# Spreading the layer-norm and int8 work of finished token chunks over single steps of an attention kernel

**Profiler page.** One profiled execution on the slowest core, in us unless ns is written; L12 is line 12 of the kernel. 1 busy time (PEld: TensorE's weight loads), 2 busy tenths in 40 slices (PEclk: granted clock), 3 DMA queues, 4 the chain that ended last, 5 costly groups with the idle time before them and its releaser, 6 DMA issues.

```text
span 1042.6 us, 35502 instructions
## 1 busy us (share of the span) xinstructions
PE 950.5 (91%) x15412; PEld 471.0 (45%) x15412; DVE 800.3 (77%) x1067; ACT 720.2 (69%) x1502; POOL 273.1 (26%) x447
## 2 busy tenths in 40 slices
PE   8899999999999999999999999899988999888872
PEld 5555545444544554455444454444444444333331
DVE  4588888887888787879877898688867898436457
ACT  3434367887878788878777776777676776787811
POOL 4333432102201211120213131423023220425414
PEclk9999999999999999999999999999999999999965
DMA  5556430003200320033003220213013310032501
GB/s 171 163 174 195 146 101 11 8 3 75 69 9 2 89 55 9 15 93 96 14 5 99 54 78 3 80 48 102 8 33 84 88 31 2 19 85 69 147 11 41
DMA packets 71840, 67.38 MB, mean 65 GB/s; under 512 B 15112, under 2 KB 65608, under 8 KB 71684
## 3 DMA queue, kind: packets, MB, share of 16 engines
q1 hardware_dynamic: 71684, 65.10, 22.6%
HBM read 43.25 MB, written 21.35 MB: 62 GB/s over the span
## 4 chain that ended last, share of the span: by engine, by line
PE 63%; DVE 19%; ACT 10%; issue 3%; POOL 2%; DMA 1%; SPq 0%; POOLq 0%; DVEq 0%; ACTq 0%
PE ps_acc L696 17%; PE ps_max L652 16%; PE ps_score L652 15%; DVE block_max L991 13%; ACT PR L922 9%; PE ps_score L575 4%; PE ps_score L582 2%; PE ps_max L650 2%; PE ps_score L767 2%; PE ps_max L670 1%; PE ps_max L767 1%; ACT accS L912 1%; PE ps_max L817 1%; DVE stats L1092 1%; DVE end_slots L1102 1%
## 5 line engine op out<-in xcount | busy, mean ns | idle before, releaser
L991 DVE TENSOR_REDUCE block_max<-ps_max 128x2 f32<-128x1024 f32 (+3 forms) x640 | 652.1, 1059 | 142.5 <-PE ps_max L652 75.8
L922 ACT ACTIVATE PR<-ps_score 128x512 f32<-128x512 f32 (+3 forms) x1280 | 618.6, 542 | 169.2 <-PE ps_score L652 150.6
L652 PE MATMUL ps_score<-QS,KS 99*32 99x512 bf16 (+3 forms) x5120 | 420.5, 349 | 33.2 <-ACT PR L922 27.4
L652 PE MATMUL ps_max<-KS,QS 96*32 96x512 bf16 (+3 forms) x4544 | 327.7, 349 | 18.2 <-DVE block_max L991 16.1
L696 PE MATMUL ps_acc<-PR,VG 128*32 128x512 f32 (+3 forms) x2560 | 297.8, 533 | 0.0
L652 PEld LDWEIGHTS ps_score<-QS,KS 99*32 99x32 bf16 x5120 | 152.1, 95 | 233.7 <-ACT PR L922 135.7
L652 PEld LDWEIGHTS ps_max<-KS,QS 96*32 96x32 bf16 x4544 | 125.3, 96 | 158.7 <-DVE block_max L991 81.8
L1209 POOL TENSOR_SCALAR_AFFINE_SELECT PR<-PR 128x512 f32<-128x512 f32 x128 | 81.7, 639 | 253.7 <-ACT PR L922 253.6
L670 PE MATMUL ps_max<-mask_q,ident_b 128*32 128x128 bf16 (+3 forms) x1808 | 96.6, 200 | 0.0
L696 PEld LDWEIGHTS ps_acc<-PR,VG 128*32 128x32 f32 x2560 | 79.6, 110 | 30.0 <-issue 1.1
L1217 POOL CAST max_parts<-neg_max 16x128 bf16<-16x128 f32 (+1 forms) x30 | 8.6, 287 | 220.9 <-ACT neg_max L907 219.5
(11 more groups left out here) (115 smaller groups left out, 529.2 us busy)
## 6 DMA issues: line engine op xcount, KB each, us to landing
QS<-qparts SPq DMA_DIRECT2D x192, 64.0 KB, 2.3
KS<-kparts SPq DMA_DIRECT2D x192, 64.0 KB, 2.4
qparts<-end_slots SPq DMA_DIRECT2D x16, 384.0 KB, 3.8
kparts<-end_slots SPq DMA_DIRECT2D x16, 384.0 KB, 3.1
PR<-in_L_attn_x SPq DMA_DIRECT2D x8, 512.0 KB, 4.5
heads_out<-accS SPq DMA_DIRECT2D x124, 32.0 KB
end_slots<-in_L_attn_x SPq DMA_DIRECT2D x6, 512.0 KB, 8.0
out_y<-end_slots SPq DMA_DIRECT2D x12, 256.0 KB, 2.2
```

What stands on the lines that cost most here:

```text
L652: m = pe.matmul(bank[t * QW:t * QW + QW, 0:w], stack[:, t * QW:t * QW + QW], moving, start=True, stop=stop)
L922: act.activation(PR[:, k % 4, j, 0:w], ps_score[:, bank_of(use), 0:w], ACT.Exp, scale=SCALE).then_inc(s_exp, 1)
L991: dve.tensor_reduce(block_max[:, h * PAIR:h * PAIR + PAIR, i, b], ps_max[:, slot_at:slot_at + PAIR, 0:w], AX.X, ALU.max).then_inc(s_reduce ...
```

**Starting point.**

| what | value |
|---|---|
| median of 3 runs | 1047.58 us |
| the profiled execution, its own time | 1044.34 us |
| its span in the trace | 1042.6 us |
| TensorE (PE) busy | 950.5 us, 91% |
| VectorE (DVE) busy | 800.3 us, 77% |
| ScalarE (ACT) busy | 720.2 us, 69% |
| GpSimd (POOL) busy | 273.1 us, 26% |
| chain of waits, by engine | PE 63%, DVE 19%, ACT 10%, issue 3%, POOL 2% |
| mean granted TensorE clock | 0.979 of full |

**Reference program.**

```python
def attn(x, Wq, Wk, Wv, Wo):                  # causal, 16 heads
    Q, K, V = proj(Wq), proj(Wk), proj(Wv)    # y = einsum('btm,nm->btn', x, W), then split in heads
    O = causal_softmax(Q @ K.T / 4) @ V       # online softmax over key blocks of 128
    return einsum('btm,nm->btn', O, Wo)

def ffn(lhs, rhs):                            # int8 product
    lhs_scale, rhs_scale = absmax(lhs, rows) / 127, absmax(rhs, columns) / 127
    q_lhs, q_rhs = round(lhs / lhs_scale), round(rhs / rhs_scale)     # clipped to int8
    return (q_lhs @ q_rhs) * lhs_scale * rhs_scale

x = layernorm(x + attn(x, Wq, Wk, Wv, Wo))
x = layernorm(x + ffn(x, ffn_weights))
```

**Change tried.** The end work of a half is given to VectorE in pieces: where one step held the residual with both tiles' statistics, or the whole of the quantising, a step now holds one piece, as a rule one instruction (`gap=1`; the scale and its reciprocal, the two aggregates and the two scaled tiles stay together). Both halves of a soon chunk start at the same step, 26 of the group and not 28, and their pieces are interleaved by two tables; the second half's last store is due at step 37 after that start (before: 18 + 17 after its own). GpSimd's second residual is due 7 steps (first half) or 2 steps (second half) ahead of the statistics that read it; before, it was 1 step. `quota` is given the costs of the pieces. The late halves keep their pieces together (`gap=0`), but their two tiles are projected in two steps and all that follows comes a step later; the halves of chunks 4 to 6 start at steps 15, 17, 24, 26, 35, 37 (before 15, 18, 23, 26, 35, 37). Chunk 7 starts at 38 and not 36 and uses buffer slot 2 in place of 1.

```diff
-    SLOT = [0, 1, 0, 1, 2, 3, 0, 1]
+    SLOT = [0, 1, 0, 1, 2, 3, 0, 2]
...
-    SOON_START = [NS * (GROUPS // B - 1 + m) + 28 for m in range(SOON)]
-    CHUNK_START = SOON_START + [LAST_GROUP + k for k in (15, 23, 35, 36)]
-    PROJECT_START = [at + 2 * s for at in SOON_START for s in range(2)]
-    HALF_START = [at + 18 * s for at in SOON_START for s in range(2)] + \
-        [LAST_GROUP + k for k in (15, 18, 23, 26, 35, 37)] + [ALL + 1, ALL + 2]
-    SOON_CHUNK_DUE = dict(sums_in=-17, sums_back=-14, load=-8, outputs=-3)
+    SOON_START = [NS * (GROUPS // B - 1 + m) + 26 for m in range(SOON)]
+    CHUNK_START = SOON_START + [LAST_GROUP + k for k in (15, 24, 35, 38)]
+    HALF_START = [at for at in SOON_START for s in range(2)] + \
+        [LAST_GROUP + k for k in (15, 17, 24, 26, 35, 37)] + [ALL + 1, ALL + 2]
+    SOON_CHUNK_DUE = dict(sums_in=-17, sums_back=-14, load=-7, outputs=-2)
...
-    SOON_DUE = dict(residual=5, rstd1=6, norm1=7, quantise=8, to_int=9, turn=10, product=12, residual2=13, moments2=14,
-                    rstd2=15, norm2=16, store=17)
-    DUE = dict(project0=0, project1=0, residual=1, rstd1=2, norm1=3, quantise=3, to_int=5, turn=6, take=6, product=7,
-               scale=8, residual2=9, moments2=10, rstd2=11, norm2=12, store=13)
+    def steps_of(**at):
+
+        return dict(residual=at["mean"], stats1_0=at["mean"] + at["gap"], stats1_1=at["mean"] + 2 * at["gap"],
+                    aggr1=at["mean"] + 3 * at["gap"], norm1_0=at["norm"], norm1_1=at["norm"] + at["gap"],
+                    amax=at["norm"] + 2 * at["gap"], lscale=at["norm"] + 3 * at["gap"], qscale=at["norm"] + 4 * at["gap"],
+                    round=at["norm"] + 5 * at["gap"], stats2_0=at["mean2"], stats2_1=at["mean2"] + at["gap"],
+                    aggr2=at["mean2"] + 2 * at["gap"], norm2_0=at["norm2"], norm2_1=at["norm2"] + at["gap"])
+
+    SOON_DUE = [dict(steps_of(mean=3, norm=8, mean2=25, norm2=29, gap=1), project0=0, project1=1, rstd1=7, to_int=14, turn=15,
+                     product=17, residual2=18, rstd2=28, store=31),
+                dict(steps_of(mean=14, norm=19, mean2=31, norm2=35, gap=1), project0=2, project1=3, rstd1=18, to_int=25, turn=26,
+                     product=28, residual2=29, rstd2=34, store=37)]
+    LATE_DUE = dict(steps_of(mean=2, norm=4, mean2=11, norm2=13, gap=0), project0=0, project1=1, rstd1=3, to_int=6, turn=7,
+                    take=7, product=8, scale=9, residual2=10, rstd2=12, store=14)
+    LAST_DUE = dict(steps_of(mean=1, norm=3, mean2=10, norm2=12, gap=0), rstd1=2, to_int=5, turn=6, take=6, product=7, scale=8,
+                    residual2=9, rstd2=11, store=13)
...
-    DVE_END = dict(residual=4700, norm1=2200, quantise=5800, moments2=2900, norm2=2200)
+    DVE_END = dict(residual=1650, stats1_0=1000, stats1_1=1000, aggr1=850, norm1_0=1060, norm1_1=1060, amax=1630, lscale=850,
+                   qscale=1700, round=1060, stats2_0=1000, stats2_1=1000, aggr2=850, norm2_0=1060, norm2_1=1060)
...
-                    for e in due(k, "norm2"):
-                        norm(work(e // 2), hid(e // 2), e, 1)
-                    for e in due(k, "moments2"):
-                        dve.wait_ge(e_res2, e + 1)
-                        moments_of(hid(e // 2), e, 1)
+                    for t in range(TPH):
+                        for e in due(k, f"norm2_{t}"):
+                            norm(work(e // 2), hid(e // 2), e, 1, t)
+                    for t in range(TPH):
+                        for e in due(k, f"stats2_{t}"):
+                            dve.wait_ge(e_res2, e + 1)
+                            stats_of(hid(e // 2), e, 1, t)
+                    for e in due(k, "aggr2"):
+                        moments_of(e, 1)
...
-                    for e in due(k, "quantise"):
-                        quantise(e)
+                    for e in due(k, "amax"):
+                        largest(e)
+                    for e in due(k, "lscale"):
+                        scales(e)
+                    for e in due(k, "qscale"):
+                        scaled(e)
+                    for e in due(k, "round"):
+                        rounded(e)
...
-                        dve.wait_ge(e_res, e + 1)
-                        moments_of(work(m), e, 0)
+                    for t in range(TPH):
+                        for e in due(k, f"stats1_{t}"):
+                            dve.wait_ge(e_res, e + 1)
+                            stats_of(work(e // 2), e, 0, t)
+                    for e in due(k, "aggr1"):
+                        moments_of(e, 0)
```

More of the change, by code:

```diff
@@ L116, in build @@
-    SOON_DUE = dict(residual=5, rstd1=6, norm1=7, quantise=8, to_int=9, turn=10, product=12, residual2=13, moments2=14,
-                    rstd2=15, norm2=16, store=17)
-    DUE = dict(project0=0, project1=0, residual=1, rstd1=2, norm1=3, quantise=3, to_int=5, turn=6, take=6, product=7,
-               scale=8, residual2=9, moments2=10, rstd2=11, norm2=12, store=13)
-    DONE_AT = max(HALF_START) + max(DUE.values())
+    SOON_START = [NS * (GROUPS // B - 1 + m) + 26 for m in range(SOON)]
+    CHUNK_START = SOON_START + [LAST_GROUP + k for k in (15, 24, 35, 38)]
@@ L122, in due @@
+    LAST_DUE = dict(steps_of(mean=1, norm=3, mean2=10, norm2=12, gap=0), rstd1=2, to_int=5, turn=6, take=6, product=7, scale=8,
+                    residual2=9, rstd2=11, store=13)
+    DUE = [SOON_DUE[e % 2] if e < SOON_HALVES else LATE_DUE if e < 2 * ENDS - 2 else LAST_DUE for e in range(2 * ENDS)]
+    DONE_AT = max(HALF_START[e] + max(DUE[e].values()) for e in range(2 * ENDS))
     def due(k, part):
-        first = PROJECT_START if part in ("project0", "project1") else HALF_START
-        soon = {"project0": 0, "project1": 1, **SOON_DUE}
@@ L126, in due @@
-        return [e for e in range(SOON_HALVES) if part in soon and first[e] + soon[part] == k] + \
-            [e for e in range(SOON_HALVES, 2 * ENDS) if part in DUE and HALF_START[e] + DUE[part] == k]
+        return [e for e in range(2 * ENDS) if part in DUE[e] and HALF_START[e] + DUE[e][part] == k]
     def chunks_due(k, part):
@@ L1087, in group, with stats_of @@
                         end_parts(NS * g + k)
[L1089 to L1092, removed]
+                def stats_of(src, e, which, t):
+                    at = e % 2 * TPH + t
+                    dve.bn_stats(stats[:, SLOT[e // 2], which, at, :], src[:, at, :]).then_inc(e_stat[which], 1)
@@ L1093, in moments_of, with norm @@
+                def moments_of(e, which):
+                    z = SLOT[e // 2]
                     dve.wait_ge(e_stat[which], TPH * (e + 1))
-                    for t in range(t0, t0 + TPH):
+                    for t in range(e % 2 * TPH, e % 2 * TPH + TPH):
                         dve.bn_aggr(moments[:, z, which, t, :], stats[:, z, which, t, :]).then_inc(e_mom[which], 1)
-                def norm(dst, src, e, which):
-                    z, t0 = SLOT[e // 2], e % 2 * TPH
+                def norm(dst, src, e, which, t):
+                    z, at = SLOT[e // 2], e % 2 * TPH + t
@@ L1100, in norm @@
                     dve.wait_ge(e_rstd[which], 2 * (e + 1))
[L1101 to L1105, removed]
+                    dve.tensor_scalar(dst[:, at, :], src[:, at, :], moments[:, z, which, at, 0:1], rstd[:, z, which, at:at + 1],
+                                      ALU.subtract, ALU.mult).then_inc(e_norm[which], 1)
@@ L1107, in quantise, with largest @@
+                rows_of = lambda e: slice(e % 2 * TPH, e % 2 * TPH + TPH)
+                def largest(e):
                     m, s = divmod(e, 2)
-                    z, t0, q0 = SLOT[m], s * TPH, QSTEPS * e
-                    rows = slice(t0, t0 + TPH)
                     dve.wait_ge(e_norm[0], TPH * (e + 1))
-                    dve.tensor_reduce(amax3[:, z, rows], half_of(hid(m), s), AX.X, ALU.max, apply_absolute_value=True)\
-                        .then_inc(e_q, 1)
-                    dve.wait_ge(e_q, q0 + 1)
+                    dve.tensor_reduce(amax3[:, SLOT[m], rows_of(e)], half_of(hid(m), s), AX.X, ALU.max,
+                                      apply_absolute_value=True).then_inc(e_q, 1)
@@ L1114, in quantise, with scales @@
+                def scales(e):
+                    z, rows = SLOT[e // 2], rows_of(e)
+                    dve.wait_ge(e_q, QSTEPS * e + 1)
                     dve.tensor_scalar(lscale[:, z, rows], amax3[:, z, rows], TINY, 1.0 / INT8_MAX, ALU.max, ALU.mult)\
                         .then_inc(e_q, 1)
-                    dve.wait_ge(e_q, q0 + 2)
+                    dve.wait_ge(e_q, QSTEPS * e + 2)
                     dve.reciprocal(linv[:, z, rows], lscale[:, z, rows]).then_inc(e_q, 1)
-                    dve.wait_ge(e_q, q0 + 3)
@@ L1119, in quantise, with scaled, rounded @@
-                    for t in range(t0, t0 + TPH):
-                        dve.tensor_scalar(work(m)[:, t, :], hid(m)[:, t, :], linv[:, z, t:t + 1], INT8_MAX,
+                def scaled(e):
+                    m = e // 2
```

(16 more changed lines are left out.)

**Predicted.** The prediction took TensorE to bound the kernel where the change acts, with VectorE close behind. From 1047.6 us it took 13 for spread bursts and added 1 for the tail: 1035.6, predicted as 1036 us, range 1026 to 1046.

**After the run.** The kernel now needs 2.4% less time.

The changed kernel takes 1022.70 us (median of 4 runs, 1021.01 to 1026.05) against 1047.88 us for the kernel before (4 runs): ratio 0.9763, 95% interval 0.9729 to 0.9797, about 25 us faster. The profiled execution took 1023.54 us, its span is 1021.5 us.

A forecast was written before the change was run, and what follows sets the result against it.

The forecast's parts named there:

- so I count half: 13 us: Groups with end work and items: half of the at most 26 us of extra TensorE idle time regained, 13 us.
- ceiling of 26 us: About 3.9 groups shared by end work and items, 6.6 us extra TensorE idle time each: at most 26 us gained.
- The wait for GpSimd: From 566 to 908 us VectorE stands 13.8 us in three waits for the second residual; earlier residuals should remove most.
- The tail term: Tail: half 13's residual, ahead of the last whole projection, moves from step 38 to 39, costing about 1 us.
- The rival: VectorE lags 0.2 us in nearly all 38 steps of four chunks: 30 us lost, near 1052 us; chance of slower 0.12.

**Why the prediction was wrong in size.**

The direction was right, and so was the ground of it: TensorE bounded the groups that have both end work and "items" (score products of the next group that TensorE makes beside each step, into two PSUM slots which VectorE empties; `quota` fixes how many go in a step), it lost time there because VectorE's work fell unevenly, and spreading that work gave the time back. How the bursts cost time was right only in part, as the second point shows. The forecast was 1036 us, 1026 to 1046; measured were 1022.7, against 1047.9 before.

**The step that failed is "so I count half: 13 us".** The prediction took TensorE's idle time with and without end work, made a ceiling of 26 us of it, and took half off, because pieces of 0.65 us exceed VectorE's mean slack of 0.55 us in a step and because projections, products and turns still take TensorE. In place of 13 us the groups with items and end work, groups 3 to 6, lost 27.8 us (456.2 to 428.4). The pieces did no harm: TensorE's idle time fell from 8.8 us to 3.3 in group 4, against 2.3 in a group without end work, and in groups 3 to 6 the longer waits of its item matmuls for VectorE fell from 14.8 to 2.3 us in all. A mean slack says what fits over many steps; a piece may exceed it in one step as long as the item slots bridge it.

**The main cause of the measured gain is two changes that work together: the quantising is spread over six steps, and the items are placed more evenly over the steps.** The prediction spoke of the first and left out the second, which the diff makes through the cost table of `quota` alone. Runs that make only one of the two, and what their traces show of groups 3 to 6 (us):

| kernel | time | groups 3 to 6 | TensorE idle there | item matmuls wait for VectorE | scores wait for ScalarE |
|---|---|---|---|---|---|
| before | 1045.53 | 456.2 | 32.9 | 14.8 | 13.8 |
| new pieces, old items | 1044.21 | 450.8 | 27.1 | 13.1 | 7.9 |
| old pieces, new items | 1043.91 | 453.3 | 30.9 | 18.3 | 8.5 |
| the change, its bursts put back | 1044.35 | 449.6 | 26.4 | 17.3 | 4.8 |
| the change | 1022.70 | 428.4 | 12.3 | 2.3 | 4.8 |

The first four were timed in one session, the change in another. In groups 3 to 6 the pieces alone gained 5.4 us and the placing alone 3.0 (in an execution 3.7 us faster than that kernel's median); both together gained 27.8, so some 19 us come only with both. (The second, fourth and last kernel also carry the new late halves, which cost about 5 us after group 6; with the late halves put back as before, the change took 1017.12 us, 28 under the kernel before.) The reason is in the steps. To quantise in one burst, the steps around it must be kept nearly free of items, or TensorE stands behind it: with the bursts back and items right behind them, TensorE idled 1.93 us behind a burst of 2.97 us. The kernel before did keep such steps nearly free, so there the quantising burst did not stop the items for long, as the prediction had it: of TensorE's stalls of 0.9 us or more in groups 3 to 6 none behind a quantising ended with VectorE. The price was paid in two other ways. First, ScalarE's conversion of the rounded values, due one step behind the quantising, waited for VectorE seven times in groups 3 to 6:

```profile
ACT end_slots L970 <- DVE end_slots L1123: 5.2, 7, 1.1
```

The exponentials behind it came late, and behind four of these waits TensorE stood 0.98 to 1.28 us for ScalarE. After the change no such wait is left (read from the traces; no run moved the conversion alone). Second, items kept out of some steps crowd others: in group 4 five steps with 5 items took 13.88 us and seven steps with 22 items 27.90 us; after the change, 14.31 us with 10 items and 23.09 us with 17. A step nearly without items isn't short, since ScalarE's exponentials set it (11.81 of 12.60 us busy in the five steps with new pieces and old items).

**Which burst.** Nearly only the quantising one, 2.97 us with its norm. With all other pieces in bursts again and the quantising alone spread, the kernel took 1025.87 us, 18.5 us better than with all bursts. Behind the bursts of residual and statistics, 1.75 us, TensorE idled 0.9 us or more at one place of groups 3 to 6.

**The wait for GpSimd was misread.** The prediction counted 13.8 us in three waits of VectorE for the second residual. The stretch it was read from ended inside group 7, and the longest of the three, 8.8 us, belongs there, where no items wait behind VectorE. In the groups with items the three waits come to 7.1 us:

```profile
DVE stats L1092 <- POOL end_slots L1265: 7.1, 3, 2.7
```

That is from 440 to 898 us in the kernel before. TensorE stood 1.39 to 1.60 us behind each. Moving the statistics right behind the residual in the new order brought no wait and no loss (1024.43 us), so the wait's own share stays open; the trace bounds it by 5 to 6 us.

**The tail term was too small.** It was put at 1 us, for one short step. With the late halves put back as before the kernel took 1017.12 us, 5.6 us less; the traces show 4.8 us (151.3 and 146.5 us from the start of group 7). Of that, 3.0 us are read in the chain: the last whole projection starts 6.0 us behind the last exponential in place of 3.0. Chunk 7's start moved from step 36 to 38 as well, and its normalising on GpSimd, 2.56 us, now comes just ahead of the masks and the reciprocal deviations (`rstd`) that the projection waits for; that this is the reason is read from the chain, as no run moved that start alone. Another 0.6 us is the projection itself, 9.24 us at a granted clock of 0.50 in place of 8.67 at 0.54. The prediction followed the residual's step and didn't look at what else GpSimd had been given in those steps.

**The ceiling of 26 us was put together from two errors that happened to cancel.** It took the extra idle time of a whole stretch with end work, 6.6 us, for 3.9 groups, but group 3 has end work only in its last steps and lost little by it: by the trace groups 3 to 6 had 23.6 us of idle time beyond that of groups without end work (32.9, less four times 2.3), and 20.6 of it came back. And it left out that TensorE's busy time could fall for the same matmuls: 423.3 to 416.1 us. The matmuls didn't get shorter (on the pages the items' take 349 ns in the mean before and after, the value products 533 and 532), so more of them ran beside each other; why is open. The Trainium skill says in "Perfetto Trace Analysis", section "Identifying the Most-Contended Engine", that matmul busy time is no good measure of how close TensorE is to its limit, and that the arithmetic done as a share of the peak and the share of weight loads are to be used. The trace agrees on the first: in group 4 the same matmuls were busy for 105.39 us and then for 103.08. On the weight loads it shows less: their busy time in group 4 rose from 51.13 to 55.14 us for the same loads, so as this profile counts it, overlapping loads once, it isn't work alone either.

**The rival**, VectorE lagging 0.2 us in nearly every step and so costing 30 us, didn't show: groups 4 to 6 each became shorter by 7.8 to 10.5 us, and the matmuls' waits for VectorE fell.

**What to carry to other kernels.**

Where two engines pass work through a few slots, read how long a burst the slots bridge (here bursts of 1.75 us passed all but once, and each of the seven of 2.97 us stopped TensorE), and spread only what is longer. A schedule that is computed from a cost table changes when the table does: compare the placed work itself, step by step, before pricing a change, and test the placing and the pieces each without the other. A step moved "by one" late in a kernel must be read on every engine in its chain, with what else stands in the same steps.

**What the runs showed of the hardware.**

A short stall can cost twice. With the bursts back, TensorE was idle for 1.93 us behind a burst, and the granted clock was 0.53 in the 3.6 us that follow, which is nearly all at 1.2 GHz and not 2.4: eight value matmuls took 2.02 us, where eight of the same shape took 1.08 us at full clock in the kernel with old pieces and new items:

```profile
587.72 1.08 PE L706 MATMUL ps_acc<-PR,VG 128*32 128x512 f32 x8
```

With the bursts back, each of the four stalls of 1.93 to 2.51 us in groups 3 to 6 was followed, or overlapped, by a stretch at a granted clock of 0.50, and none of the four of 1.13 to 1.24 us; in the kernel before, stalls of 1.39 to 1.60 us in the groups with items were followed by no such fall. The length of one stall does not settle it: with the old pieces and the new items one stall of 1.63 us was followed by a fall and six of 1.61 to 1.69 us were not, and with the statistics right behind the residual the clock fell once, at 549.9 us, after 8.9 us in which TensorE was busy for 7.57 and never idle for more than 0.55 at a time. The Trainium skill describes in "TensorE: Matmul & The Clock Gate", section "HAM oscillation — how this bites in real kernels", a kernel whose waits for DMA, of 3 to 5 us, bring TensorE back to the half clock, so that the work behind each wait starts slow; this trace agrees on the effect, behind waits for VectorE of 1.93 to 2.51 us.
